# Attention kernel of an audio tower: new order of the queues, pointwise product early, three head pairs scored at once

## The chip, the cores and the metric
The kernel runs on one core of one Trainium2 chip. The metric is the device time of one launch in microseconds, the median over several runs. A NeuronCore has five engines with their own in-order instruction queues: TensorE (PE), VectorE (DVE), ScalarE (ACT), GpSimd (POOL) and SyncE (SP, which here only starts DMAs). They meet through semaphores.

## What is computed
```python
# token stage, per batch (8 batches, 750 x 192 in, 375 x 192 out)
h = depthwise_conv(x, w_dw, 7 taps) + b_dw
h = relu(w_pw @ h + b_pw); h = max_pool_by_2(h)
h = layernorm(real(fft2(h)))
# attention with decay, 12 heads of 16
q, k, v = silu(xn @ Wq), silu(xn @ Wk), silu(xn @ Wv)     # xn = layernorm(h)
out = ((q @ k.T) * decay) @ v                             # causal, one slope per head
out = layernorm((out * sigmoid(xn @ Wg1 @ Wg2)) @ Wo)
h = h + out
# experts: each token goes to its 2 best of 8
top_vals, top_idx = top_k(layernorm(h) @ Wg + bg, 2); gates = softmax(top_vals)
h = h + sum over chosen e of gate_e * (relu(x @ W1[e] + b1[e]) @ W2[e] + b2[e])
```

## The kernel before
All arithmetic is float32. `B = 8` batches pass through a software pipeline. The function `pipeline` calls `run(x_, a_, b, c)` on every engine, where one stage handles four batches at once: `x_` is loaded, transposed and begins its convolution, `a_` is the batch before it (pointwise product, pooling, Fourier transform, first norms), `b` is the one before that (projections, scores, attention), `c` the oldest (output product, norms, router, scatter of the rows to their experts' regions). There are eleven stages; the first three and the last three lack some of the four. After them comes a short table stage and then 54 expert tiles of 128 rows (`tiles`).

Inside a stage each engine's order is written by hand in its own `run`. Nothing plans it. On TensorE of before it is: output product 0, transposes of xn, output product 1, `project` (q, k, v, gate rows, transposes of k), transposes of x2, first half of the transposes of x, router, pointwise, rank, score groups 0 to 5, transform over channels, score groups 6 to 8, `chunk_states`, transform over positions, attend 0, score groups 9 to 11, attend 1, attend 2, second half of the transposes of x. On VectorE the seven taps of the convolution (2 halves, so 14 instructions in all, `X = 6` of them in the batch's own `x_` part and 8 in its `a_` part) are filled in between the steps of the norms.

PSUM banks are handed out by three rings (`RING_A` with 2 banks, `RING_B` with 3, `RING_C` with 3). A group that takes a bank waits until the group that last had it is drained (`drained`).

Scores: the 375 positions are 3 chunks of 125. A score product (L1334) takes k of one half (96 channels = 6 heads) as weights and a block-diagonal copy of q, `q_block`, as the moving side: for each of 3 heads 125 columns, in which only the head's own 16 channels are not zero. So 12 products of 375 columns a batch. `q_block` is zeroed once by GpSimd, and SyncE fills it with 12 DMAs a batch (L491), which wait for q and are waited for by `score`. VectorE multiplies each product by the decay (`apply_decay`, L996), 12 instructions of 375 columns.

Every float32 product shows as two instructions in the trace; a transpose as one. `keep_clock(n)` issues n products of 128 columns on the identity, whose results nobody reads. `apart` issues one tiny instruction. GpSimd makes the reciprocal standard deviations (`inverse_std`), the decayed q and k, `resid`, and the six indirect DMAs of the scatter.

Of the kernel before, what the change touches and what calls it, by code (L numbers as in the profile page):

```python
# [23 lines left out]
B, S_IN, D, K = 8, 750, 192, 7  # L24
# [25 lines left out]
X = 6  # L50
# [46 lines left out]
def build(nc, a, out):  # L97
# [4 lines left out]
    with ctx:  # L102
# [59 lines left out]
        xT = sb("xT", [HD, 2, S_IN + 2 * PAD])  # L162

        area = [sb(f"area_{p}", [128, 2 * S_IN]) for p in range(2)]
        conv, pw = [t[0:HD, 0:2 * S_IN].rearrange("p (h s) -> p h s", h=2) for t in area]
        wide = sb("wide", [128, 2 * HH * S])
# [12 lines left out]
        q_block = wide[0:HD, :].rearrange("p (u h s) -> p u h s", u=2, h=HH)  # L179
# [15 lines left out]
        logit2 = sb("logit2", [CH, NC_, E])  # L195
        hit = sb("hit", [CH, NC_, E])
        top = sb("top", [CH, 4, NC_])
# [47 lines left out]
        in_a = event("in_a", 16 * 6)  # L245
# [42 lines left out]
        qb_in = event("qb_in", 16 * NH)  # L288
        k_dec_sb = event("k_dec_sb")
        q_dec_sb = event("q_dec_sb")  # L290
        sc_ps = event("sc_ps", 4 * NC_)
        sc_sb = event("sc_sb", 4 * NC_)
# [19 lines left out]
        tap_done = event("tap_done", 2 * (K - 1))  # L312
        own_ln = own("own_ln", 3)
        own_c = own("own_c", 18)
# [33 lines left out]
        def apart(eng):  # L348

            if eng is nc.gpsimd:
# [6 lines left out]
        RING_A = [(xT_sb, k, 1) for k in range(2)] + [(pw_sb, k, 0) for k in range(4)] + \  # L358
                 [(chan_sb, k, 0) for k in range(2)] + [(sine_sb, 0, 0), (y_sb, 0, 0)] + \
                 [(xT_sb, k, 1) for k in range(2, 4)]  # L360
# [9 lines left out]
        AT = {"pw": (2, 3, 4, 5), "chan": (6, 7), "xT": (0, 1, 10, 11), "sine": (8,), "cosine": (9,),  # L370
              "xnT": (0, 1), "q": (2, 3), "k": (4, 5), "v": (6, 7, 8), "g": (9, 10), "kt": (11,),
              "sc": (*range(12, 21), 23, 24, 25), "st": (21, 22),
# [29 lines left out]
        def pipeline(eng, run):  # L402

            run(0, None, None, None)
            run(1, 0, None, None)
            run(2, 1, 0, None)
            run(3, 2, 1, 0)
            with eng.Fori(2, B - 2) as b:
                run(b + 2, b + 1, b, b - 1)  # L410
            run(None, B - 1, B - 2, B - 3)
            run(None, None, B - 1, B - 2)
            run(None, None, None, B - 1)
# [11 lines left out]
        def full(t):  # L425
# [3 lines left out]
        consts_w = [(w_dw, a["w_dw"]), (b_dw, a["b_dw"])]  # L429
        consts_a = [  # L430
            (w_pw, a["w_pw"]), (b_pw, a["b_pw"]),
# [29 lines left out]
        def _(sp):  # L461
# [7 lines left out]
            for dst, src in consts_w:  # L469
                sp.dma_start(full(dst), src).then_inc(in_w.sem, 16)  # L470
            for dst, src in consts_a:
# [4 lines left out]
            def run(x_, a_, b, c):  # L476
                if x_ is not None and not (isinstance(x_, int) and x_ == 0):
                    load_x(x_)
                if first(a_):
                    for dst, src in consts_b:  # L480
                        sp.dma_start(full(dst), src).then_inc(in_b.sem, 16)
                    for dst, src in consts_c:
                        sp.dma_start(full(dst), src).then_inc(in_c.sem, 16)
                if b is not None:
                    if begun(b - 1):
                        sp.wait_ge(sc_ps.sem, sc_ps.count(b - 1))
# [1121 lines left out]
```

## Time and profile before
| what | value |
|---|---|
| median of 3 runs | 721.7 us (717.34 to 721.95) |
| the profiled execution, its own time | 719.83 us |
| its span, first to last instruction | 718.0 us |
| mean granted TensorE clock | 0.971 |
| busy: PE, DVE, ACT, POOL | 639.8, 428.9, 222.5, 239.5 us |
| chain that ended last | PE 57%, DVE 21%, issue 8%, POOL 5%, DMA 3% |
| first useful TensorE work of a stage to the same of the next | 46 to 47 us |
| stages end, experts begin | near 448 us |

### The profile page before, as it was taken

What the parts mean: (1) busy time and instruction counts of PE and PEld (TensorE: products, weight loads), DVE (VectorE), ACT (ScalarE), POOL (GpSimd) and SP (SyncE); (2) the same over time, 40 slices, a digit from 0 to 9 for tenths busy, and PEclk for the clock granted to TensorE, in tenths of its full rate; (3) what the DMA queues carried; (4) which work ended last, traced back from release to release, by engine and by line L of the source; (5) the groups of instructions that cost most, each with busy time, mean ns of one, the idle gap of its engine ahead of it and who ended that gap; (6) DMA issues with size and microseconds to landing.
All of it is one profiled execution on the core that took longest, in us unless ns stands there. A gap on an engine that the chain in (4) does not pass through costs nothing.

```text
span 718.0 us, 15425 instructions
## 1 busy us (share of the span) xinstructions
PE 639.8 (89%) x4521; PEld 515.7 (72%) x4522; DVE 428.9 (60%) x1393; ACT 222.5 (31%) x547; POOL 239.5 (33%) x271
## 2 busy tenths in 40 slices
PE   1488999989989989899898978999999999999991
PEld 1465665766657667576576778899999999999981
DVE  3457597988978889879666643344444444444441
ACT  1323213032131221312203000444555544445540
POOL 4002022543324334342243224133333333333331
PEclk9999999999999999999899989999999999999996
DMA  4301612111111111110011295133333332333324
GB/s 130 106 3 45 266 37 64 45 50 37 52 36 44 45 31 44 52 40 13 25 46 26 58 255 142 44 53 51 51 51 45 50 48 50 51 51 51 49 32 140
DMA packets 41081, 45.04 MB, mean 63 GB/s; under 512 B 10413, under 2 KB 37861, under 8 KB 40876
## 3 DMA queue, kind: packets, MB, share of 16 engines
q1 hardware_dynamic: 26172, 27.54, 13.5%
q0 software_dynamic: 14160, 16.53, 12.3%
q10 hardware_dynamic: 720, 0.60, 0.3%
q8 instruction: 16, 0.26, 0.2%
q14 instruction: 13, 0.11, 0.1%
HBM read 27.17 MB, written 17.42 MB: 62 GB/s over the span
## 4 chain that ended last, share of the span: by engine, by line
PE 57%; DVE 21%; issue 8%; POOL 5%; SPq 3%; DMA 3%; DVEq 1%; ACT 0%; POOLq 0%; ACTq 0%
PE ps L1522 15%; PE ps L1505 10%; PE ps L1254 7%; PE ps L1510 7%; PE ps L1334 6%; DVE area L918 6%; DVE stats L826 3%; PE ps L1265 2%; POOL rstd L566 2%; PE ps L1538 2%; PE ps L1233 2%; SPq L474 2%; POOL routed L595 2%; PE ps L1322 2%; DMA routed<-x,slots 1%
## 5 line engine op out<-in xcount | busy, mean ns | idle before, releaser
L1522 PE MATMUL ps<-w,wide 128*128 x648 | 116.7, 330 | 2.3 <-issue 2.3
L1522 PEld LDWEIGHTS ps<-w,wide 128*128 128x128 f32 x648 | 103.9, 190 | 7.3 <-issue 7.2
L918 DVE SCALAR_TENSOR_TENSOR area<-xT,w_dw,area 96x750 f32<-96x750 f32 x96 | 96.0, 1000 | 7.2 <-DMA rows<-in_rows 5.0
L776 ACT ACTIVATE area<-store 128x1158 f32 x54 | 63.1, 1170 | 120.0 <-PE ps L1510 60.1
L619 POOL DMA_INDIRECT total<-wide,dest x54 | 84.2, 1559 | 24.7 <-issue 13.1
L352 POOL TENSOR_TENSOR idle<-idle 1x1 f32<-1x1 f32 x62 | 11.4, 183 | 239.0 <-DVE wide L1212 145.1
L1212 DVE SCALAR_TENSOR_TENSOR wide<-ps,gate_of,x_area 128x192 f32<-128x192 f32 x54 | 22.6, 418 | 103.6 <-PE ps L1522 103.6
L1505 PE MATMUL ps<-wide,area 128*128 128x128 f32 x648 | 82.0, 277 | 0.0
L1505 PEld LDWEIGHTS ps<-wide,area 128*128 128x128 f32 x648 | 80.0, 193 | 0.2 <-issue 0.2
L595 POOL DMA_INDIRECT routed<-x,slots x48 | 63.2, 1316 | 17.4 <-issue 17.4
L1195 DVE TENSOR_SCALAR wide<-ps,area 128x128 f32<-128x128 f32 x162 | 46.9, 345 | 36.5 <-issue 32.6
L1334 PE MATMUL ps<-wide,kT 96*125 96x375 f32 x192 | 67.3, 489 | 0.1
L564 POOL TENSOR_TENSOR vp<-mv,eps 125x3 f32<-125x3 f32 x32 | 11.9, 371 | 162.4 <-DVE mv L831 162.4
L1254 PE MATMUL ps<-area,w_pw 96*96 96x374 f32 (+1 forms) x128 | 50.1, 553 | 6.6 <-DVE area L918 6.2
L996 DVE TENSOR_TENSOR store<-ps,decay 125x375 f32<-125x375 f32 x96 | 49.8, 545 | 9.5 <-PE ps L1334 5.4
L1510 PE MATMUL ps<-wide,area 64*128 64x128 f32 x648 | 51.4, 292 | 0.0
L1334 PEld LDWEIGHTS ps<-wide,kT 96*125 96x125 f32 x192 | 33.7, 186 | 22.8 <-DVE store L996 4.7
L794 ACT ACTIVATE wide<-ps,area 128x128 f32<-128x128 f32 x162 | 47.3, 367 | 5.6 <-PE ps L1510 5.6
L1510 PEld LDWEIGHTS ps<-wide,area 64*128 64x128 f32 x648 | 41.0, 189 | 6.6 <-issue 0.2
L1254 PEld LDWEIGHTS ps<-area,w_pw 96*96 96x96 f32 x128 | 23.4, 188 | 29.2 <-issue 25.7
L1242 PE MATMUL ps<-ident,x_area 125*96 125x125 f32 x96 | 15.3, 300 | 26.5 <-DMA x_area<-in_x 25.7
L1233 PE MATMUL ps<-ident 128*128 128x128 f32 x286 | 36.9, 295 | 0.6 <-ACT w_g L661 0.6
(161 smaller groups left out, 971.0 us busy)
## 6 DMA issues: line engine op xcount, KB each, us to landing
x_area<-routed SPq DMA_DIRECT2D x54, 129.5 KB
w<-in_w POOLq DMA_DIRECT2D x1, 4608.0 KB, 16.4
x_area<-in_x SPq DMA_DIRECT2D x8, 562.5 KB
store<-in_w SPq DMA_DIRECT2D x8, 384.0 KB
wide<-qT SPq DMA_DIRECT2D x96, 23.4 KB, 1.9
total<-resid SPq DMA_DIRECT2D x8, 281.2 KB
out_rows<-total SPq DMA_DIRECT2D x1, 2250.0 KB, 9.0
store<-in_w SPq DMA_DIRECT2D x16, 96.0 KB
```

The source lines that it names most:

```text
L595: nc.gpsimd.indirect_dma_start(routed, bass.IndirectOffsetOnAxis(ap=slots[:, k, i:i + 1], axis=0), x2[:, i, :], None).then_inc(scattered.s ...
L619: nc.gpsimd.indirect_dma_start(total, bass.IndirectOffsetOnAxis(ap=dest[p][:, 0:1], axis=0), yo[p][:, :], None, compute_op=ALU.add).then_i ...
L776: nc.scalar.activation(w1[p], store[:, ds(e, 1), :].rearrange("p o w -> p (o w)"), ACT.Copy).then_inc(w1_sb.sem, 1)
L794: last = nc.scalar.activation(hid[p][:, m], ps[2 + 2 * p][:, 128 * m:128 * (m + 1)], ACT.Relu, bias=w1[p][:, at:at + 1])
L918: ins = nc.vector.scalar_tensor_tensor(conv[:, half], xT[:, half, k:k + S_IN], w_dw[:, half, k:k + 1], conv[:, half], ALU.mult, ALU.add)
L996: nc.vector.tensor_tensor(scores[:, i, h0:h0 + HG], bank("B", "sc", g)[0:CH, 0:HG * CH].rearrange("p (h n) -> p h n", n=CH), decay[:, h0:h ...
L1233: mm(ps[7][:, 0:128], ident[:, :], ident[:, :], start=True, stop=True, skip_group_check=True)
L1254: last = mm(bank("A", "pw", g)[0:HD, 0:n], w_pw[:, k, HD * half:HD * (half + 1)], conv[:, k, lo:lo + n], start=(k == 0), stop=(k == 1))
L1334: mm(bank("B", "sc", g)[0:CH, 0:HG * CH], kT[:, half, CH * i:CH * (i + 1)], q_block[:, half, h0:h0 + HG, CH * i:CH * (i + 1)], start=True, ...
L1505: mm(dst(u, m), w1[p][:, at:at + 128], xrT[p][:, 0, :], start=(m == 0), stop=False, skip_group_check=True)
L1510: last = mm(dst(u, m), w1[p][64 * u:64 * (u + 1), at:at + 128], xrT[p][64 * u:64 * (u + 1), 1, :], start=False, stop=True, skip_group_chec ...
L1522: last = mm(ps[6 + p][:, 0:D], hid[p][:, m, :], w2[:, ds(e, 1), m, :].rearrange("p o d -> p (o d)"), start=(m == 0), stop=(m == FC - 1))
```

## The change
TensorE's order in a stage becomes: transposes of x, half 0; output products 0 and 1; transposes of x, half 1; pointwise; transposes of xn; q rows; transform over channels; transposes of x2; k rows; router; transform over positions; values; rank; score chunk 0; gate rows; transposes of k; score chunk 1; chunk states; attend 0; score chunk 2; attend 1; attend 2. ScalarE, VectorE and GpSimd are put in matching orders. The parts:

- Scores: `q_block` and its 12 DMAs go. ScalarE writes `q_pair` instead, two silu copies of q a half, each scaled by a per-channel 0 or 1 (`head_of`), so that one holds the even heads and the other the odd. A product takes 32 channels (one pair of heads) of k and 250 columns; the three pairs of a half sit in three row tiles of the array and write to three banks. 18 products of 250 columns a batch, 9 decay instructions of 500 columns.
- The first tap moves to ScalarE (`first_tap`), `xT` and `conv` get a second buffer, `X = 9` of the now 12 VectorE taps are done in the `x_` part. The last 3 open the next stage on VectorE, ahead of the pointwise product.
- `choose` finds the two best experts with `max` and `max_index`.
- GpSimd makes both deviations of `a_` ahead of the decay of k and of the scatter. The second `resid` step waits also for `xn`.
- VectorE multiplies chunk 0 by the decay before the second step of the norm of `a_`, and chunks 1 and 2 after it.
- SyncE issues the load of batch 1 ahead of most constants, and the rest of the constants right behind. The tables of the decay are made by ScalarE later. `keep_clock` becomes 22 in another place, 18, 30, 5 and 72 (from 22, 18, 33, 12 and 58).

```diff
@@ rings
-        RING_B = [(xnT_sb, k, 0) for k in range(2)] + [(q_sb, k, 0) for k in range(2)] + \
-                 [(k_sb, k, 0) for k in range(2)] + [(v_sb, k, 0) for k in range(NC_)] + \
-                 [(g_sb, k, 0) for k in range(2)] + [(kt_sb, 0, 0)] + \
-                 [(sc_sb, k, 0) for k in range(9)] + [(st_sb, k, 0) for k in range(2)] + \
-                 [(sc_sb, k, 0) for k in range(9, 4 * NC_)] + \
-                 [(sc_sb, 9, 0)]
+                 [(sc_sb, k, 0) for k in range(3)] + [(g_sb, k, 0) for k in range(2)] + [(kt_sb, 0, 0)] + \
+                 [(sc_sb, k, 0) for k in range(3, 6)] + [(st_sb, k, 0) for k in range(2)] + \
+                 [(sc_sb, 5, 0)] + [(sc_sb, k, 0) for k in range(6, 9)]
@@ sync
+            load_x(1)
             for dst, src in consts_d:
...
-                        sp.dma_start(q_block[DH * hl:DH * hl + DH, half, hl, :],
-                                     qT[DH * hl:DH * hl + DH, half, :]).then_inc(qb_in.sem, 16)
@@ gpsimd, after q_dec
+                if a_ is not None:
+                    own_pa.begin(a_)
+                    inverse_std(own_pa, a_, 0, 0, var_sb, rstd_sb)
+                if a_ is not None:
+                    inverse_std(own_pa, a_, 1, 1, var_sb, rstd_sb)
+                    own_pa.end()
+                if b is not None:
                     pool.wait_ge(kt_sb.sem, kt_sb.count(b))
@@ scalar
+            def first_tap(b, half, p):
+                act.wait_ge(xT_sb.sem, xT_sb.count(b, 2 * half + 1))
...
+                nc.scalar.activation(conv[p][:, half], xT[p][:, half, 0:S_IN], ACT.Identity,
+                                     bias=b_dw[:, half:half + 1], scale=w_dw[:, half, 0:1]
+                                     ).then_inc(tap0_sb.sem, 1)
...
+                        for j in range(2):
+                            nc.scalar.activation(q_pair[:, half, j], bank("B", "q", half)[0:HD, 0:S], ACT.Silu,
+                                                 scale=head_of[:, j:j + 1])
@@ vector: choose
+                for i in range(NC_):
+                    last = nc.vector.max(best[:, i, :], logit[:, i, :])
...
+                for i in range(NC_):
+                    last = nc.vector.max_index(best_at[:, i, :], best[:, i, :], logit[:, i, :])
@@ vector: run, new order
+                if a_ is not None:
+                    taps(a_, range(X, 2 * K - 2), 1 - p)
...
                 norming = norms_c(c) if c is not None else iter(())
+                next(norming, None)
+                if x_ is not None:
+                    taps(x_, range(0, 2), p)
                 next(norming, None)
                 if a_ is not None:
+                    pool_pairs(a_, 0)
+                    pool_pairs(a_, 1)
+                if x_ is not None:
+                    taps(x_, range(2, 3), p)
                 next(norming, None)
+                if x_ is not None:
+                    taps(x_, range(3, X), p)
                 if c is not None:
                     choose(c)
                 norming = norms_a(a_) if a_ is not None else iter(())
                 if a_ is not None:
                     spectrum(a_)
                 next(norming, None)
+                if c is not None:
+                    place(c)
                 if b is not None:
+                    decay_chunk(b, 0)
+                next(norming, None)
+                if b is not None:
+                    decay_chunk(b, 1)
+                    keep_state(b, 0)
+                    keep_state(b, 1)
+                    decay_chunk(b, 2)
                 next(norming, None)
                 if b is not None:
                     for i in range(NC_):
                         apply_gate(b, i)
@@ tensor
+            def score(b, i):
+                if i == 0:
+                    pe.wait_ge(q_sb.sem, q_sb.count(b))
+                    pe.wait_ge(k_sb.sem, k_sb.count(b))
+                for q in range(HP):
+                    if shared("B", "sc", HP * i + q, b):
+                        pe.wait_ge(*drained("B", "sc", HP * i + q, b))
+                for half in range(2):
+                    for q in range(HP):
+                        rows_q = slice(2 * DH * q, 2 * DH * (q + 1))
+                        last = mm(bank("B", "sc", HP * i + q)[0:CH, 2 * CH * half:2 * CH * (half + 1)],
+                                  kT[rows_q, half, CH * i:CH * (i + 1)],
+                                  q_pair[rows_q, half, :, CH * i:CH * (i + 1)], start=True, stop=True)
...
-            keep_clock(58)
+            keep_clock(72)
```

## Rows read from the trace of the kernel before
**Rows 1.** Windows of one stage: length, busy PE, PEld, DVE, ACT, POOL, clock, DMA, GB/s.
```profile
257.00:302.50 45.50, 42.17 (x273) 29.98 (x273) 39.53 (x114) 11.11 (x25) 17.88 (x18) 1.00 0.15 43
```

**Rows 2.** Timeline of TensorE, one steady stage: start, us, line, tiles, count [idle before].
```profile
257.15 5.28 PE L1254 MATMUL ps<-area,w_pw 96*96 96x376 f32 x16 [1.06 <-DVE area L918]
...
263.06 4.24 PE L1334 MATMUL ps<-wide,kT 96*125 96x375 f32 x12
267.13 2.11 PE L1265 MATMUL ps<-dft_c,store 96*125 96x192 f32 x12
269.08 2.06 PE L1334 MATMUL ps<-wide,kT 96*125 96x375 f32 x6
...
271.65 4.09 PE L1277 MATMUL ps<-store 125*125 125x95 f32 x36
...
278.67 0.37 PE L1364 MATMUL ps<-q_dec,state 96*96 96x125 f32 x2
...
282.43 0.85 PE L1242 MATMUL ps<-ident,x_area 125*96 125x125 f32 x6
...
286.14 0.84 PE L1288 MATMUL ps<-ident,xn 125*96 125x125 f32 x6 [1.06 <-DVE xn L860]
...
287.47 2.69 PE L1322 MATMUL ps<-xnT,w_q 96*96 96x375 f32 x8
289.99 2.69 PE L1322 MATMUL ps<-xnT,w_k 96*96 96x375 f32 x8
...
298.38 0.89 PE L1392 MATMUL ps<-ident,x 125*96 125x125 f32 x6 [0.81 <-DVE x L898]
...
302.43 0.87 PE L1254 MATMUL ps<-area,w_pw 96*96 96x376 f32 x2 [1.07 <-DVE area L918]
```

**Rows 3.** Timeline of VectorE, parts of the same stage.
```profile
271.64 0.61 DVE L1015 TENSOR_TENSOR state<-ps,head_mask 96x192 f32<-96x192 f32 x2
...
272.75 3.05 DVE L918 SCALAR_TENSOR_TENSOR area<-xT,w_dw,area 96x750 f32<-96x750 f32 x3
275.86 0.17 DVE L1050 COPY y<-ps 125x6 f32<-125x6 f32 x1
...
279.04 1.45 DVE L996 TENSOR_TENSOR store<-ps,decay 125x375 f32<-125x375 f32 x3
280.40 1.07 DVE L849 SCALAR_TENSOR_TENSOR h<-y,rstd,rows 125x192 f32<-125x192 f32 x3
```

**Rows 4.** Timeline of TensorE, expert part: a block in two row tiles.
```profile
506.17 0.94 PE L1510 MATMUL ps<-wide,area 64*128 64x128 f32 x12
507.04 0.33 PE L1538 MATMUL ps<-ident,x_area 128*128 128x128 f32 x1
```

**Rows 5.** Windows: the granted clock inside the pointwise products of an earlier stage.
```profile
213.00:214.00 1.00, 1.00 (x3) 0.57 (x2) 0.00 (x0) 0.10 (x1) 0.00 (x0) 0.50 0.00 0
```

**Rows 6.** Groups by line and shape, VectorE and ScalarE: busy us, mean ns.
```profile
L918 DVE SCALAR_TENSOR_TENSOR area<-xT,w_dw,area 96x750 f32<-96x750 f32 x96 | 96.0, 1000 | 7.2 <-DMA rows<-in_rows 5.0
...
L686 ACT ACTIVATE qT<-ps 96x375 f32<-96x375 f32 x16 | 7.7, 480 | 17.2 <-PE ps L1322 17.2
```

**Rows 7.** Timeline of TensorE in the first three stages.
```profile
28.64 1.46 PE L1242 MATMUL ps<-ident,x_area 125*96 125x125 f32 x6 [17.24 <-DMA x_area<-in_x]
...
59.75 0.84 PE L1288 MATMUL ps<-ident,xn 125*96 125x125 f32 x6 [2.19 <-DVE xn L860]
...
117.94 0.56 PE L1254 MATMUL ps<-area,w_pw 96*96 96x376 f32 x1 [0.98 <-DVE area L918]
```

**Rows 8.** Timeline of TensorE and ScalarE near the end of the stages.
```profile
349.25 8.23 PE L1254 MATMUL ps<-area,w_pw 96*96 96x376 f32 x16 [0.98 <-DVE area L918]
...
431.21 0.30 PE L1416 MATMUL ps<-picked,tri 125*125 125x24 f32 x2
...
433.15 13.20 PE L1233 MATMUL ps<-ident 128*128 128x128 f32 x116
...
447.54 2.23 ACT L776 ACTIVATE area<-store 128x1158 f32 x2 [0.75 <-ACT store L762]
```

More of the change, by code:

```diff
@@ L402, in pipeline @@
         def pipeline(eng, run):
[L405 to L413, printed above, removed]
+            run(0, None, None, None, 0)
+            run(1, 0, None, None, 1)
+            run(2, 1, 0, None, 0)
+            run(3, 2, 1, 0, 1)
+            with eng.Fori(1, B // 2 - 1) as bb:
+                for p in range(2):
+                    b = bb * 2 + p
+                    run(b + 2, b + 1, b, b - 1, p)
+            run(None, B - 1, B - 2, B - 3, 0)
+            run(None, None, B - 1, B - 2, 1)
+            run(None, None, None, B - 1, 0)
         def tiles(eng, run):
@@ L541, in _ @@
             for side in (slice(0, PAD), slice(PAD + S_IN, S_IN + 2 * PAD)):
-                last = nc.gpsimd.memset(xT[:, :, side], 0.0)
+                for p in range(2):
+                    last = nc.gpsimd.memset(xT[p][:, :, side], 0.0)
             last.then_inc(zeroed.sem, 1)
@@ L670, in run @@
                     act.wait_ge(zeroed.sem, 3)
+                    act.wait_ge(head_of_sb.sem, head_of_sb.count(0))
                 if b is not None:
@@ L1084, in run @@
                 if c is not None:
                     choose(c)
-                if a_ is None and b is not None:
-                    for g in range(6, 9):
-                        apply_decay(b, g)
-                if first(x_):
-                    dve.wait_ge(in_w.sem, in_w.count(0))
-                    dve.wait_ge(zeroed.sem, 1)
-                if a_ is not None:
-                    pool_pairs(a_, 0)
-                if x_ is not None:
-                    tap(x_, 0)
-                if a_ is not None:
-                    pool_pairs(a_, 1)
@@ L1112, in run @@
-                if x_ is not None:
-                    for n in range(3, X):
-                        tap(x_, n)
                 norming = norms_a(a_) if a_ is not None else iter(())
@@ L1421, in rank, with run @@
                    ).then_inc(rank_ps.sem, 1)
[L1423 removed]
+            def run(x_, a_, b, c, p):
                 if first(x_):
                     pe.wait_ge(ident_in.sem, ident_in.count(0))
[L1426 to L1430 removed]
+                if x_ is not None:
+                    transpose_x(x_, 0)
                 if first(c):
@@ L1434, in run @@
                     output(c, 0)
+                    output(c, 1)
+                if x_ is not None:
+                    transpose_x(x_, 1)
+                if first(a_):
+                    pe.wait_ge(in_p.sem, in_p.count(0))
+                    keep_clock(22)
+                if a_ is not None:
+                    pointwise(a_, 1 - p)
                 if first(b):
+                    pe.wait_ge(in_b.sem, in_b.count(0))
+                    gate_weights()
                     keep_clock(18)
@@ L1438, in run @@
                     transpose_xn(b)
-                if c is not None:
-                    output(c, 1)
-                if b is not None:
-                    project(b)
+                    rows_of_xnT(b, "q", w_q, q_ps)
+                if first(a_):
+                    pe.wait_ge(in_a.sem, in_a.count(0))
+                if a_ is not None:
+                    dft_channels(a_)
                 if c is not None:
                     if b is None:
-                        keep_clock(33)
+                        keep_clock(30)
                     transpose_x2(c)
-                if x_ is not None:
-                    transpose_x(x_, 0)
-                if a_ is None and b is not None:
-                    score(b, range(0, 6))
+                if b is not None:
+                    rows_of_xnT(b, "k", w_k, k_ps)
                 if c is not None:
```

361 lines of the change are left out of this document (152 added, 209 removed), and 2 rows, old and new, of the table AT.

## The prediction
> **What bounds the kernel now.** The views were read in this order: the windows by stage, the timeline of TensorE through one steady stage, the same stretch of VectorE, and last the first stages and the last. The profile has two parts. From about 447.5 us to the end at 718.0 the 54 expert tiles run, and not one of their lines is touched. Everything that can be won or lost lies ahead of that, in eleven stages of the software pipeline.
>
> In a steady stage TensorE is busy 42.2 of 45.5 us, VectorE 39.5, ScalarE 11.1 and GpSimd 17.9 [rows 1]. So TensorE comes first and VectorE hardly behind it. The timeline shows where TensorE stops: 1.06 us ahead of the pointwise product, for the last tap of the convolution, 1.06 us ahead of the transposes of xn, 0.81 us ahead of those of x2 [rows 2]. Both long waits come round once a stage. A stage without a fall of the clock takes 302.43 - 257.15 = 45.3 us [rows 2]. From the pointwise product of 117.94 to that of 349.25 there are five stages, 46.3 us each [rows 7, 8]. The 1.0 us between is mostly clock: in other stages the pointwise products start at the upper level, then the granted clock is 0.50, that is 1.2 GHz, for some three us [rows 5], and one such stretch even makes the 16 instructions last 8.23 us where they took 5.28 [rows 2, 8].
>
> **The scores, the largest part.** Now 24 instructions of 375 columns take 267.13 - 263.06 = 4.07 us for each 12, so 8.1 us a batch [rows 2], 0.34 us each. They become 36 instructions of 250 columns, by width 0.34 x 250/375 = 0.226 us each, so 8.1 us again if the array does them one by one: 2.7 us for each chunk of 12. If the three row tiles run beside each other it is a third, 0.9 us. The trace has one block in two row tiles, L1510, with banks of its own for each tile as here: 12 instructions in 507.04 - 506.17 = 0.87 us [rows 4]. A product of 96*125 weights and 192 columns takes (269.08 - 267.13)/12 = 0.162 us [rows 2], so one of 128 columns 0.108, and twelve in a row would take 1.30, six side by side 0.65. So tiles do run side by side, and the block pays 0.22 us over the ideal. I take 0.9 + 0.2 = 1.1 us a chunk, 3.3 us a stage instead of 8.1. The ends are 0.9 and 2.7.
>
> A rule of the Trainium skill speaks against this part: "TensorEngine Tiling (Array Packing)", section Tiling Modes, says that changing the tiling mode drains TensorE. The new order goes into row tiles and out again three times a stage. By that rule, if each way, in and out, cost the 0.22 us that I lay on a chunk once, it would be 0.66 us more a stage and some 5 us in all. I keep the row, since its block enters and leaves the tiles too and has both in its 0.22 us.
>
> **VectorE.** Twelve decays of 375 columns take (280.40 - 279.04)/3 = 0.45 us each [rows 3], 5.4; nine of 500 columns at most 0.60 each, 5.4. Even. The two first taps leave for ScalarE; the other taps take 1.0 us each [rows 6]. The first tap has no row of its own here, so between 0.5 and 1.0 us each: 1 to 2 us are saved. `max` and `max_index` have no row: six short instructions at worst as long as a third of the 1.07 us of three norm steps of 192 columns (0.36 us, rows 3), at best 0.1. They take the place of nine dependent ones. I take this as 1 us less, between 1.5 less and nothing. So VectorE comes to about 39.5 - 2.5 = 37 us a stage.
>
> **ScalarE and the DMAs.** Four more silu copies of 375 columns at 0.48 us [rows 6], and two first taps of 750 columns at most twice that each, 1.9 + 1.9 = 3.8 us, on an engine with 11.1 of 45.5 us used [rows 1]. The cover is the 5.1 us of pointwise products for the taps. For the q copies it is the channel transform: the scores come more than 10 us later. They cost nothing. The 12 DMAs a batch leave SyncE, on whose queue the loads of x stand. In a steady stage nothing waits for them. Their removal is worth something in the last attention stage only.
>
> **A new steady stage, walked through** with full clock, from the first of the 3 leading taps. The taps take 3 x 1.02 = 3.1 us [rows 3], and the pointwise product starts at 3.3. TensorE then has a string: pointwise 5.1, transposes of xn 0.7, a wait of 0.6 for ScalarE's copy, q rows 289.99 - 287.47 = 2.5, channel transform 1.95, x2 transposes 0.7, k rows 2.5, router 1.3 (12 products, one weight load each, about 0.11), position transform 4.0, values 1.95 (as the channel transform), rank 0.8 [rows 2]. It ends at 25.4. All its inputs come in time: VectorE has done first norm step, taps, second norm step and pooling at 10.6 (three norm steps of 2.3 us, five taps), x2 at 13.8, `choose` at 22.7, where rank begins at 24.6. So the old waits for xn and x2 are gone, and that for the tap has become the 3.3 us ahead of pointwise.
>
> Then the engines take turns. Score chunk 0 ends at 26.5. VectorE has the spectrum and the first norm step, 279.04 - 275.86 = 3.2 us [rows 3], from 22.8, and `place`, about 1.0: 27.0. Its first decay ends 27.6, and only then is the bank of gate rows 0 free. Gate rows 2.5: 30.1. k transposes 0.5 and their copy 0.5: 31.1. Here the late one is the copy, since score chunk 1 takes its bank. Score chunk 1 1.1: 32.2. Three decays 1.8: 34.0. The state steps 272.75 - 271.64 = 1.1 [rows 3]: 35.1. Score chunk 2, whose bank the second state had: 36.2. Decays 1.8: 38.0. Attend 2 takes half of 282.43 - 278.67 = 3.8 [rows 2], 1.9: 39.9. Last gate step 0.4: 40.3. Ten hand-overs at 0.06 to 0.1 make it 41.2 us. **Gain 45.3 - 41.2 = 4.1 us a stage.** GpSimd's new order is harmless in this walk: the second deviation (1.1 us) ends about 32.3, the decayed k, some 1.1 us later, 33.4, still ahead of the state products, which wait for decays at 34.0. Its scatter starts there, six indirect DMAs later, and ends in the next stage ahead of the x2 step. If its cover were gone, each us would count in full.
>
> **Head.** Batch 1's x reaches TensorE at 28.64 after a wait of 17.24 us [rows 7]. It is issued earlier now, but behind the same constants. Between nothing and 10 us are possible; I take 3. The norm of batch 0 then ends at 57 instead of 59.75. The next stage opens with head masks and decay table (2.3 us) and three taps: pointwise 1 starts at 62.4, slow from the idle time (5.1 + 1.7), then 36 clock-keeping instructions of 0.11 (3.9) and the gate weights, 1. From 74, 14.2 us of string without batch c, then 15.8 of turns: 104, and pointwise 2 at 107.5 to 109. It stood at 117.94 [rows 7]. **Gain 9.**
>
> **Tail.** From pointwise 7 to the last rank it is now 431.21 - 349.25 = 82.0 us [rows 8]. New: 37.5 for the rest of that stage, then a stage with the output norm ahead (17.0: two outputs 2, norms and deviations 7.5, x2 transposes 0.7, k 2.5, router 1.3, `choose` and rank 3.0) and the turns 15.7, and a last one of 18.5 with its router at the lower clock. That is 88.7. The clock falls in the waits for the norms: 2 more. `keep_clock(72)` is 28 instructions more, 13.20/116 x 28 = 3.2 us, behind which the biases and ScalarE's weights (447.54) stand [rows 8]; against that the first products of the experts are warm again, 1.8. So 1 more. **Loss 10.**
>
> **Sum.** 5 x 4.1 = 20.5, plus 9, minus 10: 19.5 us. The profiled execution took 719.83 us, 1.8 more than its span of 718.0, and lies 1.9 under the median 721.7. Against it: 700.3. Against the median: 702. I say **702 us**.
>
> **Rivals.**
> 1. The forecast, row tiles side by side and stages of 41 to 43 us: chance 0.60. With a chunk at 0.9 or 1.5 us and other sizes off, 688 to 715.
> 2. Row tiles side by side, but VectorE is all that is left: the waits of the turns are filled, 38 us a stage, 3.2 x 8 = 26 less: 676. For it: VectorE has 37 us to do. Against it: the turns depend on each other. 0.08. The page on tiling, section PSUM Bottleneck, says that emptying PSUM may become the limit after tiling; this would be such a case.
> 3. The clock. The old stage has TensorE waiting three times, about 1 us each; the new one waits for decays, copy and states within 10 us. If a stretch of 1.2 GHz like that of rows 5 comes two times a stage instead of once in two, that is 1.5 x 1.7 x 8 = 20 more: 722. For it: a wait of 1.06 stood ahead of the slow pointwise products. Against: much of the lost time falls beside VectorE. 0.18.
> 4. Slower: the 32-row tiles do not run side by side (their weights are 125 columns wide, each load may stop the others). Then a chunk is 2.7 us instead of 1.1, all three stand in the turns, 3 x 1.6 x 8 = 38 more: 740. It decides from 1.1 + 19.5/24 = 1.9 us a chunk. For it: no block of 32 rows is in the trace. Against: rows 4. 0.14.
>
> **Chances.** About 1%, 7 us, is what a measurement of this kernel can tell from none. Of case 1 nine in ten and all of case 2 are faster: 0.62; with the mild half of case 3, 0.68. Within 1%: the rest of cases 1 and 3, 0.17. Slower: case 4 and a remainder, 0.15. Range 686 to 727: it leaves out case 2 and the most of case 4.
>
> **What would show it.** L1334's successor: 12 instructions in 1.1 us right (chunk near 2.7 wrong). Pointwise to pointwise 41 to 43 us in the loop. VectorE waiting for scores or states of some tenths each. ScalarE under 16 us a stage. GpSimd's decayed k not the releaser of the state products. Pointwise 2 near 108 and the last rank near 411. A clock of 0.50 over more than one stretch of 3 us a stage would be case 3. The prediction would be wrong also if `max` and `max_index` took over 0.5 us each, since rank then waits.

## The result, and the profile after

The changed kernel takes **730.7 us** (median of 4 runs, 729.5 to 735.65), the kernel before beside it 721.83 (717.34 to 722.75). The ratio is 1.0122, 95% interval 1.0073 to 1.0171: 1.2% slower, where 702 us and a gain of 19.5 were forecast. It also lies above the range. The profiled execution took 730.41 us with a span of 728.5, 10.5 longer than that of before.

What has changed shows first in the view of the core (span and mean granted clock; it was 0.971 before) and in the profile page's slices of TensorE's busy share:

```profile
core 0: 728.5 us, clock 0.919
```

```profile
PE   1565989899898898989987889899999999999991
```

That page's row of the granted clock, in the same 40 slices, reads 9986999899899898968998878999999999999995: levels below 9 are scattered over the whole attention part. Summed over windows of 0.5 us from 20 to 460 us, TensorE stood at 1.2 GHz for 99.0 us; in the kernel before it was 30.7. Below, this sum is called the slow time of a kernel.

The timeline of TensorE gives the marks: the pointwise products of the stages (L1257, which was L1254), and the last rank (L1422) with what follows. The columns are as in [rows 2].

```profile
62.55 7.75 PE L1257 MATMUL ps<-wide,w_pw 96*96 96x376 f32 x16 [9.80 <-DVE wide L949]
...
110.33 2.11 PE L1257 MATMUL ps<-area,w_pw 96*96 96x376 f32 x6 [0.34 <-ACT xT L657]
...
246.09 8.13 PE L1257 MATMUL ps<-wide,w_pw 96*96 96x376 f32 x16 [2.98 <-DVE wide L949]
...
338.86 6.97 PE L1257 MATMUL ps<-wide,w_pw 96*96 96x376 f32 x16 [1.66 <-DVE wide L949]
...
434.55 0.46 PE L1422 MATMUL ps<-picked,tri 125*125 125x24 f32 x2
...
437.45 18.97 PE L1236 MATMUL ps<-ident 128*128 128x128 f32 x144
...
456.36 0.26 PE L1493 MATMUL ps<-ident,b_rows 48*128 48x48 f32 x1
...
460.25 2.90 PE L1508 MATMUL ps<-wide,area 128*128 128x128 f32 x12 [2.68 <-ACT wide L806]
```

Against [rows 7, 8], with the first expert product of before:

```profile
450.24 2.28 PE L1505 MATMUL ps<-wide,area 128*128 128x128 f32 x12
```

| stretch | before | after | difference | forecast |
|---|---|---|---|---|
| to pointwise 2 | 117.94 | 110.33 | -7.6 | -9 |
| pointwise 2 to 7, five stages | 231.3 | 228.5 | -2.8 | -20.5 |
| pointwise 7 to the last rank | 82.0 | 95.7 | +13.7 | +8.7 |
| last rank to the first expert product | 19.0 | 25.7 | +6.7 | +1 |
| experts, to the end of the span | 267.8 | 268.2 | +0.5 | 0 |

Of the 30 us between forecast and result the stages are 17.7, the two stretches of the tail 5.0 and 5.7, the head 1.4.

**One steady stage.** The same timeline from the stage that starts at 155.15:

```profile
155.15 5.28 PE L1257 MATMUL ps<-wide,w_pw 96*96 96x376 f32 x16 [0.85 <-DVE wide L949]
...
177.24 1.12 PE L1338 MATMUL ps<-wide,kT 32*125 32x250 f32 x12
179.56 4.45 PE L1323 MATMUL ps<-xnT,w_g 96*96 96x375 f32 x8 [1.19 <-DVE store L1019]
183.84 0.57 PE L1311 MATMUL ps<-ident,kT 96*125 96x96 f32 x4
185.09 1.12 PE L1338 MATMUL ps<-wide,kT 32*125 32x250 f32 x12 [0.67 <-ACT k_tok L774]
186.93 1.54 PE L1352 MATMUL ps<-v_area,k_dec 125*96 125x96 f32 x8 [0.73 <-DVE store L1019]
188.40 1.89 PE L1374 MATMUL ps<-store,v_area 125*32 125x125 f32 x24
190.22 1.20 PE L1338 MATMUL ps<-wide,kT 32*125 32x250 f32 x12
...
199.51 0.87 PE L1257 MATMUL ps<-area,w_pw 96*96 96x376 f32 x2 [0.82 <-DVE area L949]
```

The score chunk takes 1.12 us, as forecast. The stage takes 44.4 us, not 41.2. The gate rows (L1323) have the shape of the q rows, which take 2.77, and need 4.45; the states and the first attend products (L1352, L1374) need 1.54 and 1.89, where 1.06 each is their time at 2.4 GHz (in a kernel below). The windows over these two stretches name the reason (columns as in [rows 1]):

```profile
181.00:183.00 2.00, 2.00 (x5) 0.97 (x4) 1.84 (x10) 0.48 (x1) 0.00 (x0) 0.50 0.00 0
...
188.00:190.00 2.00, 2.00 (x27) 1.56 (x26) 1.21 (x5) 0.00 (x0) 1.70 (x2) 0.50 0.35 83
```

Clock 0.50, that is 1.2 GHz, with TensorE busy all the time, twice in a stage. Below, a fall is such a drop from 2.4 to 1.2 GHz. Without the two falls the stage would be 44.4 - 1.7 - 1.5, about 41.2 us (an estimate: the gate rows' 4.45 - 2.77, and what the rows from 186.93 to 191 take over their time at 2.4 GHz). So the total of the forecast's walk comes out, but its full clock doesn't. What was to be tested was whether the clock is the whole matter, and what brings it down: **A**, the waits for decays and copy behind the score chunks, or **B**, the score products themselves, each of which uses 32 of the array's 128 rows (in the changed kernel three of them run side by side).

### The profile page after: what moved, and what is told of

The parts are those of the page before. It is cut to its first block and busy times, and to the rows that moved or that the text cites. A ratio compares the mean times of both kernels' runs of the same rounds, so it can differ in the third digit from the quotient of the medians.

```text
span 728.5 us, 15433 instructions
## 1 busy us (share of the span) xinstructions
PE 630.3 (87%) x4625; PEld 515.5 (71%) x4626; DVE 401.2 (55%) x1371; ACT 251.1 (34%) x595; POOL 224.0 (31%) x272
## 5 line engine op out<-in xcount | busy, mean ns | idle before, releaser
L561 POOL TENSOR_TENSOR vp<-mv,eps 125x3 f32<-125x3 f32 x32 | 7.7, 241 | 204.2 <-DVE mv L862 204.2
L1198 DVE TENSOR_SCALAR wide<-ps,area 128x128 f32<-128x128 f32 x162 | 46.9, 345 | 42.0 <-issue 32.6
L1019 DVE TENSOR_TENSOR store<-ps,decay 125x500 f32<-125x500 f32 x72 | 44.4, 672 | 42.2 <-PE ps L1338 42.1
L601 POOL DMA_INDIRECT routed<-x,slots x48 | 57.6, 1200 | 17.2 <-issue 16.9
L949 DVE SCALAR_TENSOR_TENSOR area<-xT,w_dw,area 96x750 f32<-96x750 f32 x48 | 51.0, 1069 | 13.0 <-ACT area L666 11.8
L949 DVE SCALAR_TENSOR_TENSOR wide<-xT,w_dw,wide 96x750 f32<-96x750 f32 x48 | 50.7, 1062 | 9.3 <-ACT wide L666 5.5
L1513 PE MATMUL ps<-wide,area 64*128 64x128 f32 x648 | 50.9, 289 | 0.0
L1513 PEld LDWEIGHTS ps<-wide,area 64*128 64x128 f32 x648 | 40.5, 188 | 6.6 <-issue 0.2
L1257 PE MATMUL ps<-wide,w_pw 96*96 96x376 f32 (+1 forms) x64 | 28.1, 606 | 15.3 <-DVE wide L949 15.3
L657 ACT ACTIVATE xT<-ps 96x375 f32<-96x375 f32 x32 | 13.8, 474 | 79.1 <-PE ps L1245 78.9
L694 ACT ACTIVATE area<-ps,b_pw 96x376 f32<-96x376 f32 (+1 forms) x32 | 18.2, 570 | 60.8 <-PE ps L1257 60.8
L1323 PE MATMUL ps<-xnT,w_g 96*96 96x375 f32 x64 | 31.4, 653 | 9.0 <-DVE store L1019 9.0
```

The lines of the kernel that those rows point to most:

```text
L601: nc.gpsimd.indirect_dma_start(routed, bass.IndirectOffsetOnAxis(ap=slots[:, k, i:i + 1], axis=0), x2[:, i, :], None).then_inc(scattered.s ...
L949: ins = nc.vector.scalar_tensor_tensor(conv[p][:, half], xT[p][:, half, k:k + S_IN], w_dw[:, half, k:k + 1], conv[p][:, half], ALU.mult, A ...
L1019: nc.vector.tensor_tensor(pair(scores[:, i]), bank("B", "sc", g)[0:CH, 0:4 * CH].rearrange("p (u x) -> p u x", u=2), pair(decay[:, :, :]), ...
L1198: last = nc.vector.tensor_scalar(hid[p][:, FC // 2 + m], ps[3 + 2 * p][:, 128 * m:128 * (m + 1)], w1[p][:, at:at + 1], 0.0, ALU.add, ALU.max)
L1257: last = mm(bank("A", "pw", g)[0:HD, 0:n], w_pw[:, k, HD * half:HD * (half + 1)], conv[p][:, k, lo:lo + n], start=(k == 0), stop=(k == 1))
L1323: last = mm(bank("B", name, half)[0:HD, 0:S], w[:, k, HD * half:HD * (half + 1)], xnT[:, k, :], start=(k == 0), stop=(k == 1))
```

## Experiments

"The changed kernel" is meant where an edit has no other base. A filler is a product of the identity with itself into a bank not in use, two records in the trace; `keep_clock` is made of the same. In `fill_wait` the first number is how many, the second the bank. Each ratio is to the kernel before as timed again beside that run. Its medians were 723.25 to 724.95 us, so a difference of 1 or 2 us between experiments says nothing.

**e1_tail58: the old length of the last `keep_clock`.**

```diff
-            keep_clock(72)
+            keep_clock(58)
```

> The changed kernel with the last keep_clock back at 58 products instead of 72. Theory (the 28 extra instructions stand ahead of the biases and so of the experts' first weights; they ended 3 us after the first rows had landed, at 0.13 us an instruction): 730.4 becomes 725 to 727, and the experts' first full product starts 3.7 us earlier. Rival (they cost nothing, since they bring the clock back that the first tiles need): 730 to 731.

731.58 us (728.14 to 732.99), ratio to before 1.0114 [1.0069, 1.0159]: no gain. The products took 15.73 instead of 18.97 us, and from last rank to first expert product it was 22.5 instead of 25.7 us. But in this run the clock fell elsewhere, once for 20.5 us from 138 on, and the last rank came 2.7 us later (slow time 96.5). While the place of the falls changes from run to run, 3 us of tail can't be read from the total.

**e2_fill: fillers in the short waits.** They remove no wait; they give TensorE work in it.

```diff
                     score(b, 0)
+                    fill_wait(5, 6)
                     rows_of_xnT(b, "g", w_g, g_ps)
                     transpose_k(b)
+                    fill_wait(3, 6)
                     score(b, 1)
+                    fill_wait(3, 6)
                     chunk_states(b)
...
+                    fill_wait(4, 2)      # ahead of pointwise
...
+                    fill_wait(2, 4)      # ahead of the q rows
```

> The changed kernel with products on the identity put on TensorE where it waits in each stage that has a batch b: 5 behind score chunk 0, 3 behind the transposes of k, 3 behind score chunk 1, 4 ahead of pointwise, 2 ahead of the q rows. Nobody reads them, and each block is about as long as the wait (5 are 1.07 us at 2.4 GHz). Theory (the clock that falls in these waits is what the forecast missed): the stretches at 1.2 GHz in the loop vanish, pointwise to pointwise 45.7 becomes 41.5 to 42.5 us, the time 700 to 712. Rival (the stages are held by hand-overs and VectorE; the low clock only falls where TensorE waits anyway): the fillers add their own lateness, 730 to 738.

714.18 us (711.9 to 715.03), ratio 0.9865 [0.9833, 0.9898]. The slow time fell from 99.0 to 41.0 us, and 16.5 us of the total with it. Five stages take (325.29 - 110.67)/5 = 42.9 us, and no fall is left in them: over that stretch the granted clock is 1.00.

**e3_fill_tail58: both edits.**

> Both edits of e1_tail58 and e2_fill. Theory: the gains add, 696 to 708, below the kernel before. Rival of the clock: as e1 or worse, 726 to 735.

709.38 us (707.05 to 710.29), ratio 0.9806 [0.977, 0.9841]: the shorter `keep_clock` is now worth 4.8 us. TensorE's timeline in the stage that answers to the one above, and then the same two windows:

```profile
217.14 1.12 PE L1342 MATMUL ps<-wide,kT 32*125 32x250 f32 x12
218.19 1.38 PE L1234 MATMUL ps<-ident 128*128 128x128 f32 x10
219.46 2.77 PE L1327 MATMUL ps<-xnT,w_g 96*96 96x375 f32 x8
...
223.30 1.12 PE L1342 MATMUL ps<-wide,kT 32*125 32x250 f32 x12
224.35 0.94 PE L1234 MATMUL ps<-ident 128*128 128x128 f32 x6
225.24 1.07 PE L1356 MATMUL ps<-v_area,k_dec 125*96 125x96 f32 x8
226.24 1.06 PE L1378 MATMUL ps<-store,v_area 125*32 125x125 f32 x24
...
240.17 2.53 PE L1261 MATMUL ps<-wide,w_pw 96*96 96x376 f32 x6 [3.23 <-DVE wide L949]
```

```profile
181.00:183.00 2.00, 2.00 (x21) 1.54 (x21) 1.07 (x2) 0.00 (x0) 1.80 (x4) 1.00 0.00 0
188.00:190.00 2.00, 1.96 (x34) 1.22 (x28) 1.88 (x6) 0.00 (x0) 1.69 (x2) 1.00 0.36 97
```

The gate rows take 2.77 and the states 1.07: the two rows that were long are at their shape's time, at the same places behind the scores. So the changed order does pay, once the clock is held. One fall is left in the five stages, of 3.4 us behind the wait of 3.23; in e1, the same kernel without fillers, there are five, 44.4 us in all. This doesn't yet tell A from B, since a filler both closes the wait and uses 128 rows.

**e4_full_height: score products over all 96 channels.**

```diff
-                        rows_q = slice(2 * DH * q, 2 * DH * (q + 1))
+                        rows_q = slice(0, HD)
```

> The changed kernel with each score product taking all 96 channels of the half instead of the 32 of its pair of heads (the scores are then sums over six heads, so the output differs): same count and width, no row tiles. If the tiles ran side by side, a chunk goes from 1.1 to 2.6 or 2.7 us. Theory A (the waits bring the clock down): the falls stay, and the time rises by up to 3 x 1.5 x 8 = 36 us, to 750 to 766. Rival B (narrow products of 32 rows count as little work and bring the clock down): the falls go, which gives 3 to 4 us a stage back, 730 to 745.

One run, 728.87 us beside a median of 723.71 for the kernel before; slow time 44.5. The timeline:

```profile
180.66 2.78 PE L1338 MATMUL ps<-wide,kT 96*125 96x250 f32 x12
183.37 2.77 PE L1323 MATMUL ps<-xnT,w_g 96*96 96x375 f32 x8
185.97 0.57 PE L1311 MATMUL ps<-ident,kT 96*125 96x96 f32 x4
187.22 2.77 PE L1338 MATMUL ps<-wide,kT 96*125 96x250 f32 x12 [0.67 <-ACT k_tok L774]
```

Each chunk takes 2.8 us instead of 1.1, and behind it the gate rows start without a wait and take 2.77. Five stages are (339.49 - 114.73)/5 = 45.0 us, with one fall in them (from 248 us), against 45.7 in the changed kernel: what the row tiles save there is lost again by the clock. They save 1.7 us of the array's time on each of three chunks, but less of the stage. A stage without a fall takes 202.43 - 158.64 = 43.8 us, 2.6 more than the 41.2 estimated above, and not 4.8: the wait for the first decays is gone, the longer chunk stands in its place. So this run too changes both, the height and the waits.

**e5_fill_narrow: e3 with fillers of 32 rows,** `ident[0:32, :]` for both operands. The waits are filled as in e3, but with products on as few rows as one score product has.

> e3_fill_tail58 (709.4 us) with the fillers of the stages made of 32 rows instead of 128: same count, same 128 columns, same time each. Theory A (the waits bring the clock down, any work in them holds it): 707 to 713, no falls in the loop. Rival B (what counts is how much of the array a product uses, so the 32-row products of the scores are themselves part of the cause): the falls come back, one or two a stage at 1.7 us, 720 to 732.

717.0 us (715.42 to 718.68), ratio 0.9889 [0.9834, 0.9943]; slow time 58.0. The base without fillers is e1, with 731.58 us and a slow time of 96.5. Narrow fillers bring back most of that, so a wait in itself matters (A), but not all: 7.6 us above e3 (6 by the ratios), with falls in the stages again, from 312.5 and from 333 us.

**e12_narrow_serial: all score products on the first 32 channels.** Then they share one row tile and run one after the other. Number and width of the instructions are those of e4, TensorE has no more waits than there and only the height differs.

```diff
-                        rows_q = slice(2 * DH * q, 2 * DH * (q + 1))
+                        rows_q = slice(0, 2 * DH)
```

> e4_full_height's counterpart: the changed kernel without fillers, all score products on the first 32 channels of the half, so that they share one row tile and run one by one (the scores are those of one pair of heads each, the output differs). Same instructions, widths and, by the queue, the same 2.6 us a chunk as in e4, but a quarter of the array's rows. Theory A (only waits bring the clock down): as e4, 725 to 732, clock 0.96 and no falls behind the scores. Theory B (what counts is also how much of the array works): falls behind the score chunks as in the changed kernel, clock 0.91 to 0.93, 740 to 760.

**809.62 us** (802.98 to 815.63), ratio 1.1187 [1.1057, 1.1317], mean clock 0.85, slow time 190.4 up to 460 us. TensorE's timeline and then a window in it:

```profile
198.35 2.80 PE L1338 MATMUL ps<-wide,kT 32*125 32x250 f32 x12
201.08 4.46 PE L1323 MATMUL ps<-xnT,w_g 96*96 96x375 f32 x8
...
206.62 3.88 PE L1338 MATMUL ps<-wide,kT 32*125 32x250 f32 x12 [0.67 <-ACT k_tok L774]
...
213.77 5.36 PE L1338 MATMUL ps<-wide,kT 32*125 32x250 f32 x12
```

```profile
213.00:219.00 6.00, 6.00 (x25) 4.15 (x18) 1.35 (x2) 0.00 (x0) 3.01 (x3) 0.50 0.33 86
```

The first chunk starts at 2.4 GHz (2.80 us, as at full height). The gate rows follow without any wait and run at 1.2 GHz. The third chunk takes 5.36 us, in a window in which TensorE is busy 6.00 of 6.00 us at clock 0.50. In e4 the windows from the third chunk on, 192 to 199 us, show 1.00. So for products on 32 rows that run one after the other B is shown: even the fastest of the four executions is 74 us above e4, and nothing but the height was changed. Two things are not shown. In the changed kernel three such products run side by side, and with its waits filled (e3) no fall stands behind a score chunk in the five stages, so what they add there is open. And the few rows are not told apart from the 32-row tile in which such a product runs; the experts' products on 64 rows (L1513), two tiles side by side, run at a granted clock of 1.00 from 600 to 620 us of the changed kernel. The Trainium skill, "TensorE: Matmul & The Clock Gate", section What's actually happening, has the clock follow how busy TensorE has been; by the busy share this window should be at 2.4 GHz. The measurement decides: what counts as busy for the clock is not the busy time that a profile prints.

**e6_unroll: e3 with the loop over pairs of batches written out.** In the changed kernel the body of the loop is two stages. At its one jump back VectorE stood still though nothing was missing. Its timeline there, in the changed kernel, and then in e6:

```profile
242.91 3.06 DVE L949 SCALAR_TENSOR_TENSOR wide<-xT,w_dw,wide 96x750 f32<-96x750 f32 x3 [2.69 <-issue]
```

```profile
234.80 4.43 DVE L949 SCALAR_TENSOR_TENSOR wide<-xT,w_dw,wide 96x750 f32<-96x750 f32 x3
```

```diff
-            with eng.Fori(1, B // 2 - 1) as bb:
+            for bb in range(1, B // 2 - 1):
```

> e3_fill_tail58 with the loop over the two pairs of stages written out, so that no engine jumps back. The loop's body is now two stages long, and at the one jump back VectorE stood 2.7 us for nothing that the profile names, ahead of the leading taps. Theory (the jump costs it): the wait of 3.2 us ahead of pointwise in the fifth stage becomes 0.5, and the time is 2 to 5 us less, 704 to 707. Rival (the stop is code that has to be loaded either way): no change, 708 to 711.

708.92 us (704.28 to 711.16), ratio 0.9768 [0.9701, 0.9835]. The wait ahead of that pointwise product fell from 3.23 to 0.61 us, and the stages stand 42.4 us apart without exception (154.53, 196.91, 239.28, 281.66). The fall behind that wait, which made the product take 6.97 instead of 5.28 us in e3, is gone too, so that in the traces five stages are 4.7 us shorter than in e3. In the total this is within the spread of the runs.

**e7_head: the decay table behind the leading taps, the clock-keeping products ahead of pointwise 1** (24 instead of 18 behind it), on e3.

```diff
                     head_masks()
-                    causal_decay()
                 if a_ is not None:
                     taps(a_, range(X, 2 * K - 2), 1 - p)
+                if first(b):
+                    causal_decay()
...
+                if first(b):
+                    keep_clock(24)
...
                     gate_weights()
-                    keep_clock(18)
```

> e3_fill_tail58 with the first stage that has a batch b changed: the decay table behind the leading taps instead of ahead, 24 clock-keeping products ahead of pointwise and none behind it instead of 18 behind. Theory: pointwise 1 starts 1.7 us earlier and takes 5.2 instead of 7.8, and 3.9 us of products go from the path: 8 us, 700 to 703. Rival (the next stage waits for VectorE's other work): under 3 us, 706 to 709.

701.19 us (698.02 to 708.39), ratio 0.9663 [0.9607, 0.9719]. TensorE's timeline:

```profile
53.38 6.57 PE L1241 MATMUL ps<-ident 128*128 128x128 f32 x48
61.59 5.28 PE L1262 MATMUL ps<-wide,w_pw 96*96 96x376 f32 x16 [1.64 <-DVE wide L949]
```

Pointwise 1 takes 5.28 us instead of 7.75, nothing has to be kept behind it, and pointwise 2 starts at 102.41, where e3 had 110.03: 7.6 us, against 8.2 between the medians. The trace is of the slowest of the four executions, 708.39 us, in which a stretch of 20.5 us at 1.2 GHz from 366 on, where e3 had 3.4, gave most of it back.

**e8_resid_early: e3 without GpSimd's wait for xn ahead of its residual step.** Three taps take 3.05 us in [rows 3] and 4.37 from 287.90 in the changed kernel, where GpSimd's residual step (L607, 1.43 us) starts at 287.97. The edit was to part them.

```diff
-                    pool.wait_ge(xn_sb.sem, xn_sb.count(a_))
```

> e3_fill_tail58 with GpSimd's residual step no longer waiting for the xn step of VectorE. In the changed kernel the step runs beside the leading taps, which then take 4.4 us for three instead of 3.1. Theory (they disturb each other, and the taps are on the path to pointwise, the xn step is not so much): it may now fall on the xn step or still on the taps, since the scatter ahead of it ends late anyway: 707 to 711, no change within 2 us. Rival (the wait was what put it on the taps): 3 to 8 us less, 702 to 706.

708.61 us (706.97 to 713.12), ratio 0.9793 [0.9729, 0.9858]: nothing gained. What holds the step is not the wait but the six scatters ahead of it on GpSimd's queue, which follow each other every 1.5 us. Two stages of this run, VectorE and GpSimd:

```profile
190.67 4.26 DVE L948 SCALAR_TENSOR_TENSOR area<-xT,w_dw,area 96x750 f32<-96x750 f32 x3
191.68 1.42 POOL L606 TENSOR_TENSOR resid<-h,rows 125x576 f32 x1
...
234.14 1.43 POOL L606 TENSOR_TENSOR resid<-h,rows 125x576 f32 x1
237.06 3.06 DVE L948 SCALAR_TENSOR_TENSOR wide<-xT,w_dw,wide 96x750 f32<-96x750 f32 x3 [3.84 <-issue]
```

In the first the step starts beside the taps, which take 4.26. In the second, at the loop's jump, it is over before they start, and they take 3.06. All traces agree: 3.05 or 3.06 us without overlap, 3.36 and 3.70 in the changed kernel where 0.50 and 0.83 us of the step lie beside the taps, 4.24 to 4.59 where all 1.42 do (stages from 100 to 345 us). No edit moved the step on purpose, but the taps lengthen by nearly as much as it overlaps them.

**e9_tail: e3 with 18 fillers ahead of the x2 transposes in the last stage with scores, and b1's transpose ahead of the last `keep_clock` instead of behind.**

```diff
+                    if b is not None and a_ is None:
+                        fill_wait(18, 3)
...
+            pe.wait_ge(b1_in.sem, b1_in.count(0))
+            tr(ps[6][:, 0:E * FC], b1_rows[:, :], ident[0:E * FC, 0:E * FC]).then_inc(b1_ps.sem, 1)
             keep_clock(58)
```

> e3_fill_tail58 with two edits at the end: 18 filling products between the q rows and the transposes of x2 in the last stage with scores, where TensorE waited 4.3 us, and the transpose of the biases ahead of the last keep_clock instead of behind it. Theory: the low stretch of that stage goes (2 us), and ScalarE's first weights no longer stand behind the keep_clock products, 2 to 4 us: 703 to 706. Rival (the clock falls later in the same waits, and the first rows' landing sets the start): 707 to 710.

704.94 us (703.88 to 711.04), ratio 0.9775 [0.9692, 0.9857]. TensorE's timeline:

```profile
417.51 0.34 PE L1502 MATMUL ps<-ident,b_rows 48*128 48x48 f32 x1
417.78 15.21 PE L1240 MATMUL ps<-ident 128*128 128x128 f32 x116
...
434.74 0.33 PE L1553 MATMUL ps<-ident,x_area 128*128 128x128 f32 x1 [0.65 <-DMA x_area<-routed]
...
435.01 1.50 PE L1520 MATMUL ps<-wide,area 128*128 128x128 f32 x12
```

The first expert products follow their rows at once and take 1.50 us; in the changed kernel they waited 2.68 us for ScalarE, which has the weights and the rows to copy behind the biases, and took 2.90. From last rank to them it is 20.5 us, against 21.9 in e3 and 25.7 in the changed kernel. The intervals of e9 and e3 overlap, so the total alone shows no gain.

**e11_before_fill: the kernel before with fillers in its three waits,** 5 ahead of the transposes of xn, 4 ahead of those of x2, 5 ahead of pointwise.

> The kernel before, with fillers in its own three waits: 5 products ahead of the transposes of xn, 4 ahead of those of x2, 5 ahead of pointwise. Theory (the clock costs the old kernel about 1 us a stage, 46.3 against 45.3): 3 to 7 us less, 715 to 720, so most of e3's gain belongs to the changed kernel. Rival (fillers help either kernel alike): 705 to 712.

715.51 us (712.92 to 717.96, 9 runs), ratio 0.9906 [0.9871, 0.994]; slow time 23.9. Five stages take (341.44 - 115.09)/5 = 45.3 us, the drop-free stage of [rows 2]. So fillers give the old order about 1% and the new one 2.6% (1.0122 to 0.9865 in e2). The 30.7 us of slow time of the kernel before are at the low end for it: that trace has a mean clock of 0.971, its executions beside e11 0.957 to 0.969. With the clock held in both, the stages are 45.3 us against 42.4 (e6): 2.9 gained of the 4.1 forecast. The 1.2 that is missing is about what the leading taps lose beside GpSimd's step (e8). What the fillers themselves add to a stage was not measured.

**e10_all: e3, e6, e7 and e9 together.**

> The edits of e6_unroll, e7_head and e9_tail on e3_fill_tail58. Theory: they lie in different places, so they add: 9 + 3 + 4 us less than 709.4, 692 to 698. Rival: the end takes back what the head gives, 699 to 704.

**698.06 us** (695.59 to 700.32), ratio 0.9665 [0.9593, 0.9737]: 32.6 us less than the changed kernel and 25 less than the kernel before. Clock 0.974, slow time 23.9. Stages from 61.01, 103.53, 146.02, 188.41, 230.81, 273.19 to 315.58. This is the version that beats both; on e7 alone it gains 3 us, less than the spread of the runs.

## Why the prediction was wrong, point by point

- **The steady stage: near in its walk, wrong in its clock.** "A new steady stage, walked through with full clock": the full clock was the step that failed. A chunk takes 1.05 to 1.12 us (1.1 forecast, so the row tiles run side by side), VectorE is busy 35.9 us a stage (37), ScalarE 14.8 (under 16), and without its falls a stage would be about 41.2 us (41.2 forecast). The window of the stage that starts at 155.15:

```profile
155.15:199.51 44.36, 40.52 (x284) 29.48 (x285) 35.94 (x109) 14.79 (x32) 16.06 (x18) 0.92 0.15 39
```

- The clock was put down as rival 3, priced at 20 us over the whole kernel, and given 0.18 because "much of the lost time falls beside VectorE". It does not: both falls come where the engines take turns, so that each longer product delays a decay. Between 110 and 339 us TensorE stood 44.3 us at 1.2 GHz. At half speed that is 22 us of work lost. The five stages miss 22.5 us (45.7 against 41.2 each). Of these the jump back is 2.7 and the leading taps beside GpSimd's step 2.9, which leaves some 17 us for the clock, by this estimate; the rest of the 22 did not hold up the stage. Fillers took 14 us from the five stages and 16.5 from the total (e2), although the jump and the leading taps cost 3 us more in the stages of e2. The price of 20 us held about; the chance was far too low.
- Its cause was only half seen. The prediction counted waits. The runs show two causes: waits (e5 closes them with narrow products, 58.0 instead of the 96.5 us slow time of e1) and products on 32 rows that run one by one (e12 against e4). Whether the score products of the changed kernel, three side by side, have a part in its falls stays open, as no run fills its waits without adding products.
- **The rule on mode switches, weighed and set aside:** the trace agrees with the row. The chunk in e3 starts at 217.14 and the filler behind it at 218.19, 1.05 us. In e4 the 12 products have a slot of 183.37 - 180.66 = 2.71 us, a third of which is 0.90: some 0.15 for both ways together, an estimate. The drain that the Trainium skill names ("TensorEngine Tiling (Array Packing)", Tiling Modes) lies within that.
- **Rival 4** fell in its condition (a chunk is 1.1, not 2.7) and would have been wrong in its price too: e4 has the long chunk and loses 2.6 us a stage, not 4.8, because the first chunk's length covers a wait.
- **VectorE's short instructions:** `MAX8` 0.155 and `FIND_INDEX8` 0.160 us, inside the bounds 0.1 to 0.36; each `max_index` shows a second instruction, `MATCH_VALUE_LOAD`, of 0.08 us. The first tap on ScalarE takes 1.01 us, a little over the 0.96 given as most, and is hidden.
- **GpSimd's new order, called harmless.** The walk looked at its deviations, the decayed k and the end of the scatter, and gave the leading taps 3.1 us. But the residual step behind the scatter now lies beside those taps: they take 3.70, 3.68, 3.06, 4.37 and 3.36 us in the five stages of the changed kernel, and 4.29 to 4.43 in those of e6, where 1.2 to 1.4 us of each 42.4 is this (e8).
- **The head, 7.6 instead of 9.** Pointwise 1 came at 62.55 (62.4 forecast) and took 7.75 instead of 6.8. What was there to be had, the prediction passed over: the idle 9.80 us ahead of it (e7, 7.6 us more).
- **The tail to the last rank, 13.7 instead of 8.7.** The term "2 more" for the clock was mis-sized: the slow time of this stretch is 25.6 us, and 13.1 in the kernel before. Half of the 12.5 us between them is lost, 6.3 instead of 2.
- **`keep_clock(72)`, 6.7 instead of 1.** It was priced at 0.11 us an instruction from [rows 8] and credited with warm expert products. It runs at 18.97/144 = 0.13, since its first 6 us, to 443.5, are at 1.2 GHz. It ends at 456.36, three us behind the first rows that VectorE takes up at 453.44, and b1's transpose behind it holds up ScalarE, so that the first product comes at 460.25 and takes 2.90. The 28 instructions more cost 4.8 us (e3 against e2), and with the transpose ahead of them the first products no longer wait for ScalarE (e9).
- **The loop** was no step of the prediction. The new body is two stages. Its one jump costs VectorE 2.7 us, and in the changed kernel the pointwise products behind it take 8.13 instead of 5.28 us, as the clock falls there.

## What to carry to other kernels

When a change shortens TensorE's work by packing or by new hand-overs, walk the new stage once more for the clock: each short wait on the path is a candidate, and so are products of few rows that run one by one. The price of a fall is up to half of the time that TensorE spends in it. Test it with a few full-height filler products in the waits before the order itself is judged; here they alone turned a loss of 1.2% into a gain of 1.3% (e2). And a `keep_clock` is to end ahead of the data that it waits for, with nothing behind it that another engine needs.

## What the runs showed of the hardware

- Products on 32 rows, one after the other without a pause, do not hold 2.4 GHz: e12 took 809.62 us and e4, the same instructions on 96 rows, 728.87. From score chunk 0 to the next pointwise product TensorE was busy 32.1 of 33.0 us at a mean clock of 0.64 in e12 (198 to 231), and 21.0 of 22.0 at 1.00 in e4 (180 to 202).
- Three row tiles of 32 rows with 125 columns of weights run side by side: 12 instructions of 250 columns in 1.05 us from start to start, against 2.71 on 96 rows (e4).
- The jump back of a loop with a body of two stages cost VectorE 2.69 us without work in the changed kernel and 3.84 in e3; with the loop written out it was gone (e6).
- Three taps on VectorE take 3.05 us alone, and 4.24 to 4.59 with GpSimd's residual step of 1.42 us beside them. Beside two of its scatters alone they take 3.05 (272.75 in the kernel before).
